# Front of a ViT layer with experts: embedding, q/k and residual products in rounded f32r passes with rests

### What does this kernel compute?

```python
h = patchify(x) @ W + b + pos_emb            # 32 images x 16 patches = 512 tokens, 768 -> 192
q = (h @ Wq.T + bq) * 16**-0.5; k = h @ Wk.T + bk; v = h @ Wv.T + bv
probs = softmax(q @ k.T)                     # per patch and head: over the 32 images, 12 heads of 16
h = layernorm(h + (probs @ v) @ Wout.T + bout)
gates = softmax(h @ Wr + br); top_g, top_i = top_k(gates, 2)
for e in range(8):                           # experts, 192 -> 768 -> 192
    out += w_e * (gelu(h @ W1[e] + b1[e]) @ W2[e] + b2[e])
return layernorm(h + out)                    # all float32
```

### Which lines change?

The embedding and q, k and residual operands are split into a rounded f32r value (ScalarE) and a rest (VectorE). An embedding block is five f32r passes in place of two f32 products: for the first 128 features rounded by rounded, rest of weight by rounded, rounded by rest of x; for the last 64 the rest and the rounded weight lie side by side, so that one pass gives both halves, which are added later. Positions and token bias come in a transfer of their own, are added and split by GpSimd, and enter the sum in two passes against a broadcast one-hot. q/k takes three products for the first 128 features and two for the last 64. The value weights are packed per head parity (96 columns for 192), their result is spread with masks when ScalarE copies it, and the four evictions become two of two parts each. The residuals move ahead of the attention products, and the third q/k product ahead of the scores. Short products on the identity ("warm") are put behind q/k, the values and the attention units.

```diff
             for c in range(KC):
                 sp.dma_start(xw_sb[:, c, :], xw[c]).then_inc(xw_in[c], 16)
+                if c == 2:
+                    sp.dma_start(postok[:, :, 0:E], postok_in).then_inc(pos_here, 16)
...
+            nc.gpsimd.tensor_tensor(pos[:, :], postok[:, 0, :], postok[:, 1, :], ALU.add) \
+                .then_inc(pos_sum, 1)
+            nc.gpsimd.tensor_copy(pos_r[:, :], pos[:, :]).then_inc(pos_hi, 1)
+            nc.gpsimd.tensor_tensor(pos_r[EB:POS_ROWS, :], pos[EB:POS_ROWS, :],
+                                    pos_r[EB:POS_ROWS, :].bitcast(F32), ALU.subtract) \
+                .then_inc(pos_ready, 1)
...
+            for c in range(KC):
+                act.wait_ge(xw_in[c], 16)
+                nc.scalar.copy(xw_hi[:, c, EB:EB + E + TOKENS], xw_sb[:, c, :]) \
+                    .then_inc(xw_hi_ready, 1)
+            act.wait_ge(wqk_here, 16)
+            nc.scalar.copy(wqk_hi[:, :, :], wqk[:, :, :]).then_inc(wqk_hi_ready, 1)
+            act.wait_ge(ha_done, 1)
+            nc.scalar.copy(ha_hi[:, :], bank[0]).then_inc(ha_hi_ready, 1)
+            act.wait_ge(hb_done, 1)
+            nc.scalar.copy(hb[:, :], bank[1]).then_inc(hb_sum, 1)
+            act.wait_ge(ha_lo_ready, 1)
+            nc.scalar.copy(ha[:, :], bank[0]).then_inc(ha_ready, 1)
...
-            exponentials(0)
             for h in range(2):
                 nc.scalar.activation(q_b[EB:P, :, h, :],
...
             def copy_v(i):
                 act.wait_ge(v_done, i + 1)
-                nc.scalar.copy(v_blk[:, 2 * i:2 * i + 2, :].rearrange("p a e -> p (a e)"),
-                               bank[(i + 1) % 4][:, 0:2 * E]).then_inc(v_ready, 1)
+                for h in range(2):
+                    nc.scalar.activation(
+                        v_blk[:, 4 * i:4 * i + 4, :]
+                        .rearrange("p a (r h d) -> p a r h d", h=2, d=HD)[:, :, :, h, :],
+                        bank[1 + i][:, 0:2 * E].rearrange("p (a r d) -> p a r d", a=4, d=HD),
+                        ACT.Identity, scale=col(C_VMASK + h)).then_inc(v_ready, 1)
+            exponentials(0)
             exponentials(1)
+            copy_v(0)
             exponentials(2)
-            copy_v(0)
             copy_v(1)
-            copy_v(2)
-            copy_v(3)
...
+            for c in range(KC):
+                dve.wait_ge(xw_hi_ready, c + 1)
+                nc.vector.tensor_tensor(xw_hi[:, c, 0:EB], xw_sb[:, c, 0:EB],
+                                        xw_hi[:, c, EB:2 * EB].bitcast(F32), ALU.subtract) \
+                    .then_inc(wt_lo_ready, 1)
+                nc.vector.tensor_tensor(xw_lo[:, c, :], xw_sb[:, c, EB:EB + EA + TOKENS],
+                                        xw_hi[:, c, 2 * EB:2 * EB + EA + TOKENS].bitcast(F32),
+                                        ALU.subtract).then_inc(xw_lo_ready, 1)
+            dve.wait_ge(wqk_hi_ready, 1)
+            nc.vector.tensor_tensor(wqk_lo[:, :, :], wqk[:, :, :], wqk_hi[:, :, :].bitcast(F32),
+                                    ALU.subtract).then_inc(wqk_lo_ready, 1)
+            dve.wait_ge(ha_hi_ready, 1)
+            nc.vector.tensor_tensor(ha_lo[:, :], bank[0], ha_hi[:, :].bitcast(F32), ALU.subtract) \
+                .then_inc(ha_lo_ready, 1)
+            nc.vector.tensor_tensor(hb[0:EB, :], bank[1][EB:P, :], hb[0:EB, :], ALU.add) \
+                .then_inc(hb_sum, 1)
+            nc.vector.tensor_copy(hb_r[0:EB, :], hb[0:EB, :]).then_inc(hb_hi_ready, 1)
+            nc.vector.tensor_tensor(hb_r[EB:P, :], hb[0:EB, :], hb_r[0:EB, :].bitcast(F32),
+                                    ALU.subtract).then_inc(hb_lo_ready, 1)
-            embedded(0, ha_done, ha_ready)
-            embedded(1, hb_done, hb_ready)
...
+            for c in range(KC):
+                embed_rounded(c)
+                if c == 4:
+                    positions()
+                if c:
+                    embed_rest(c - 1)
+            embed_rest(KC - 1)
+            pe.wait_ge(wqk_lo_ready, 1)
+            pe.wait_ge(ha_hi_ready, 1)
+            for part in range(2):
+                qk(bank[2 + part], part, 0, wqk_hi, ha_hi, start=True)
+                qk(bank[2 + part], part, 0, wqk_lo, ha_hi)
+            pe.wait_ge(ha_lo_ready, 1)
+            for part in range(2):
+                qk(bank[2 + part], part, 0, wqk_hi, ha_lo)
             pe.wait_ge(ha_ready, 1)
+            qk(bank[0], 2, 0, wqk_hi, ha_hi, start=True)
+            qk(bank[0], 2, 0, wqk_lo, ha_hi)
+            qk(bank[0], 2, 0, wqk_hi, ha_lo)
+            pe.wait_ge(hb_lo_ready, 1)
+            qk_last(bank[2], 0).then_inc(q_done, 1)
+            qk_last(bank[3], 1).then_inc(k_done, 1)
+            qk_last(bank[0], 2).then_inc(tail_done, 1)
+            warm(WARM_QK)
...
             scores(0)
-            qk(bank[0], 2, 1).then_inc(tail_done, 1)
             scores(1)
             pe.wait_ge(wv_here, 16)
             values(0)
+            warm(WARM_VALUES, bank[3])
             pe.wait_ge(tail_ready, 3)
             pe.wait_ge(ssub, 1)
             scores(2)
             values(1)
-            values(2)
-            values(3)
+            warm(WARM_VALUES, bank[3])
...
+            residual(0)
+            residual(3)
+            pe.wait_ge(v_ready, 2)
+            residual(1)
+            pe.wait_ge(v_ready, 4)
+            residual(2)
             pe.wait_ge(ssub, 3)
-            pe.wait_ge(v_ready, 4)
-            pe.wait_ge(fold_ready, 1)
             attend(0, 6)
-            residual(0)
-            residual(1)
+            warm(WARM_ATTEND, bank[5])
             attend(1, 6).then_inc(attn_a_done, 1)
-            residual(2)
-            residual(3)
+            warm(WARM_ATTEND, bank[5])
             attend(2, 4).then_inc(attn_b_done, 1)
```

More of the change, by code:

```diff
@@ L20 @@
 WARM_START = 7
+WARM_QK = 3
+WARM_VALUES = 3
+WARM_ATTEND = 2
 WARM_NORM = 6
@@ L27, with build @@
 C_MASK, C_BVA, C_BVB, C_EPS = 54, 56, 57, 58
-C_ENO, C_BR, C_WR, C_TOKB, C_POS, C_END = 60, 68, 76, 92, 94, 126
-def build(nc, xw, cols_in, wqk_in, wv_in, wout_in, w1, w2, b2, out):
+C_ENO, C_BR, C_WR, C_VMASK, C_END = 60, 68, 76, 92, 94
+def build(nc, xw, cols_in, postok_in, wqk_in, wv_in, wout_in, w1, w2, b2, out):
     E = 192
@@ L62, in build @@
         cols = sb("cols", [P, C_END])
-        wqk = sb("wqk", [P, 2, 2 * E])
-        wv = sb("wv", [P, 2, 2, E])
+        ident_r = sb("ident_r", [P, P], F32R)
+        fold_r = sb("fold_r", [P, EB], F32R)
+        POS_ROWS = EB + PATCHES
+        postok = sb("postok", [POS_ROWS, 2, 2 * P])
+        pos = sb("pos", [POS_ROWS, 2 * P])
+        pos_r = sb("pos_r", [POS_ROWS, 2 * P], F32R)
+        wqk = sb("wqk", [P, 2, 2 * E])
+        wqk_hi = sb("wqk_hi", [P, 2, 2 * E], F32R)
+        wqk_lo = sb("wqk_lo", [P, 2, 2 * E], F32R)
+        wv = sb("wv", [P, 2, 2, E // 2])
+        attn_a = sb("attn_a", [P, 2, 256])
+        attn_b = sb("attn_b", [EB + 1, 2, 256])
         wout = sb("wout", [P, 2, E])
@@ L105, in stage @@
         def stage(scope):
-            return lambda name, shape: scope.enter_context(nc.sbuf_tensor(name, shape, F32))
+            return lambda name, shape, dt=F32: scope.enter_context(nc.sbuf_tensor(name, shape, dt))
         with ExitStack() as embedding:
             of = stage(embedding)
-            xw_sb = of("xw_sb", [P, KC, TOKENS + E])
+            xw_sb = of("xw_sb", [P, KC, E + TOKENS])
+            xw_hi = of("xw_hi", [P, KC, EB + E + TOKENS], F32R)
+            xw_lo = of("xw_lo", [P, KC, EA + TOKENS], F32R)
         with ExitStack() as attention:
             of = stage(attention)
-            hT = of("hT", [P, 2, TOKENS])
+            ha_hi = of("ha_hi", [P, TOKENS], F32R)
+            ha_lo = of("ha_lo", [P, TOKENS], F32R)
+            ha = of("ha", [P, TOKENS])
+            hb = of("hb", [P, TOKENS])
+            hb_r = of("hb_r", [P, TOKENS], F32R)
             q_a = of("q_a", [P, PATCHES, 2, IMGS])
@@ L127, in build @@
             v_blk = of("v_blk", [P, P8, E])
-            attn_a = of("attn_a", [P, 2, 256])
-            attn_b = of("attn_b", [EB + 1, 2, 256])
         h_hi = [sb(f"h_hi{i}", [P, HT, TOKENS], F32R) for i in range(2)]
@@ L137, in build @@
         cols_here = sem("cols_here")
+        pos_zero = sem("pos_zero")
+        pos_here = sem("pos_here")
+        pos_sum = sem("pos_sum")
+        pos_hi = sem("pos_hi")
+        pos_ready = sem("pos_ready")
+        ident_r_ready = sem("ident_r_ready")
+        xw_hi_ready = sem("xw_hi_ready")
+        wt_lo_ready = sem("wt_lo_ready")
+        xw_lo_ready = sem("xw_lo_ready")
+        wqk_hi_ready = sem("wqk_hi_ready")
+        wqk_lo_ready = sem("wqk_lo_ready")
         wqk_here = sem("wqk_here")
@@ L152, in build @@
         hb_done = sem("hb_done")
+        ha_hi_ready = sem("ha_hi_ready")
+        ha_lo_ready = sem("ha_lo_ready")
         ha_ready = sem("ha_ready")
-        hb_ready = sem("hb_ready")
+        hb_sum = sem("hb_sum")
+        hb_hi_ready = sem("hb_hi_ready")
+        hb_lo_ready = sem("hb_lo_ready")
```

(115 more changed lines are left out.)

### What does the profiler show before the change?

The page is one execution under the profiler, slowest core; times in us unless marked ns, Lnnn a source line. Parts: engine busy times, 40 slices in busy tenths (PEclk is TensorE's granted clock), DMA queues, the critical chain, the costliest instruction groups (busy, mean ns, idle before and its releaser), DMA issues.

```text
span 163.3 us, 3402 instructions
## 1 busy us (share of the span) xinstructions
PE 154.0 (94%) x1332; PEld 123.5 (76%) x1332; DVE 87.6 (54%) x181; ACT 81.8 (50%) x134; POOL 62.8 (38%) x42
## 2 busy tenths in 40 slices
PE   6999999599999999999999999999999999999980
PEld 6433476497567878878987997898798799789980
DVE  1003669226635499934870683485088168248573
ACT  3000184456783969307903960970694295089120
POOL 3000014730096009795029307804910960603242
PEclk9999999999999999999999999999999999999998
DMA  4999200032000800082700360080040000000002
GB/s 153 374 411 422 106 4 0 4 112 88 0 0 14 325 4 2 8 307 51 313 0 0 81 251 9 0 304 33 0 144 0 0 0 0 0 4 2 0 24 72
DMA packets 4348, 14.79 MB, mean 91 GB/s; under 512 B 616, under 2 KB 1264, under 8 KB 4336
## 3 DMA queue, kind: packets, MB, share of 16 engines
q1 hardware_dynamic: 4192, 14.56, 24.2%
q10 hardware_dynamic: 144, 0.06, 0.2%
HBM read 14.23 MB, written 0.39 MB: 90 GB/s over the span
## 4 chain that ended last, share of the span: by engine, by line
PE 85%; DVE 6%; ACT 4%; issue 2%; POOL 0%; ACTq 0%; POOLq 0%
PE banks L892 23%; PE banks L855 19%; PE banks L863 10%; PE banks L899 10%; PE banks L699 3%; PE banks L718 3%; PE banks L753 2%; PE banks L692 2%; PE banks L704 2%; PE banks L788 1%; PE banks L738 1%; PE banks L838 1%; PE banks L812 1%; PE banks L925 1%; ACT q_b L355 1%
## 5 line engine op out<-in xcount | busy, mean ns | idle before, releaser
L892 PE MATMUL banks<-w_s,h_hi 128*128 128x384 f32 x192 | 56.9, 364 | 0.4 <-DVE acc L624 0.3
L293 POOL TENSOR_TENSOR w_lo<-raw,w_hi 128x768 fp32r<-128x768 f32 x16 | 31.7, 2001 | 53.8 <-DVE w_hi L438 41.3
L561 DVE TENSOR_TENSOR h_lo<-banks,h_hi 128x512 fp32r<-128x512 f32 x48 | 32.6, 687 | 36.2 <-ACT banks L408 36.2
L406 ACT ACTIVATE h_hi<-banks,cols 128x512 fp32r<-128x512 f32 x48 | 34.3, 714 | 28.9 <-PE banks L863 28.8
L899 PE MATMUL banks<-w_s,h_lo 128*128 128x192 f32 x192 | 43.8, 255 | 0.0
L892 PEld LDWEIGHTS banks<-w_s,h_hi 128*128 128x128 f32 x192 | 34.5, 189 | 3.7 <-issue 2.2
L899 PEld LDWEIGHTS banks<-w_s,h_lo 128*128 128x128 f32 x192 | 36.1, 190 | 0.0
L408 ACT ACTIVATE banks<-banks,cols 128x512 f32<-128x512 f32 x48 | 33.1, 690 | 0.0
L299 POOL TENSOR_TENSOR w_s<-raw,w_s 128x1152 fp32r<-128x1152 f32 x8 | 21.3, 2666 | 6.6 <-DVE w_s L442 6.6
L624 DVE SCALAR_TENSOR_TENSOR acc<-banks,gate,acc 128x384 f32<-128x384 f32 x28 | 17.2, 614 | 4.9 <-PE banks L892 4.8
L855 PE MATMUL banks<-xa_hi,w_hi 128*128 128x512 f32 x48 | 19.5, 406 | 0.2 <-ACT xa_hi L393 0.2
(11 more groups left out here) (114 smaller groups left out, 158.4 us busy)
## 6 DMA issues: line engine op xcount, KB each, us to landing
raw<-in_w_dram SPq DMA_DIRECT2D x8, 768.0 KB, 5.8
raw<-in_w_dram SPq DMA_DIRECT2D x8, 576.0 KB, 3.8
xw_sb<-in_xw_dram SPq DMA_DIRECT2D x6, 352.0 KB, 4.9
wqk<-in_wqk_dram SPq DMA_DIRECT2D x1, 384.0 KB, 6.8
wv<-in_wv_dram SPq DMA_DIRECT2D x1, 384.0 KB, 7.3
out_dram<-y_out SPq DMA_DIRECT2D x4, 96.0 KB, 1.6
wout<-in_wout_dram SPq DMA_DIRECT2D x1, 192.0 KB, 8.8
cols<-in_cols_dram ACTq DMA_DIRECT2D x1, 63.0 KB, 3.7
```

The costliest lines, as they stand in the source:

```text
L293: nc.gpsimd.tensor_tensor(w1_lo[slot][:, part], raw1[slot][:, part], w1_hi[slot][:, part].bitcast(F32), ALU.subtract) \
L406: nc.scalar.activation(h_hi[par][:, tile, :], src, ACT.Gelu, bias=bias) \
L561: nc.vector.tensor_tensor(h_lo[par][:, t, :], bank[t], h_hi[par][:, t, :].bitcast(F32), ALU.subtract) \
L892: return pe.matmul(b[:, 0:2 * E], h_hi[par][:, t, tok], w2_s[par][:, t, :, :].rearrange("p a e -> p (a e)"), start=start, stop=stop, skip_ ...
```

### What were the times without the change?

| | before |
|---|---|
| time, median of 3 | 164.96 us (164.61 to 170.3) |
| profiled execution, its time | 165.15 us |
| its span | 163.3 us |
| granted TensorE clock, mean | 0.996 |
| PE busy | 154.0 us (94%) |
| PEld (weight loads) busy | 123.5 us (76%) |
| DVE / ACT / POOL busy | 87.6 / 81.8 / 62.8 us |
| chain that ended last | PE 85%, DVE 6%, ACT 4%, issue 2% |
| embedding, L699 and L704 | PE busy 6.0 and 3.2 us |
| q and k, L718 | PE busy 5.7 us |
| values, L753, x128 | PE busy 5.6 us |

### What was expected?

TensorE was taken to set the pace nearly everywhere (busy 94% of the span, 85% of the chain). Projections beginning 3.8 us earlier, all behind shifting unchanged, gave 165 - 3.8 = 161.1 us as written, range 159.4 to 163.4.

### Faster or slower?

Change in run time: +1.3%.

| | before | changed, 4 executions | changed, 12 later ones |
|---|---|---|---|
| median | 165.15 us | 167.36 us | 165.98 us |
| all | 164.61 to 170.3 | 166.8, 167.09, 167.62, 171.18 | 164.64 to 168.21 |
| ratio to before | | 1.0134 [1.008, 1.0187] | 1.0055 [1.002, 1.0089] |
| profiled: time, span, mean clock | 165.15, 163.3 us, 0.996 | 167.09, 165.3 us, 0.979 | 165.5, 163.7 us, 0.989 |

The ratio leaves out the executions that lie clearly above the fastest of their kernel; the medians count all. The change makes the kernel slower, by 0.5 to 1.3%. The forecast was 161.1 us.

The account below looks back on a forecast made before the run.

Parts of the forecast that it names:

- Everything behind shifts as it is, TensorE-bound.: From the projections to the end: all stages unchanged, only begun 3.8 us earlier, giving 161.1 us.
- the way to a loss: Embedding stretched by VectorE's rests and TensorE's waits, clock lowered by gaps, issue gap moved: 166 to 168 us; over 2% slower: 0.07.
- The front's gain, 3.8 us: Up to the projections: attention follows the softmax, its products done at about 31 against 34.84, so projections begin 3.8 us earlier.
- The start: Embedding to q: embedding ends at 13.1 to 13.2 against 13.6, q at about 16.8 against 16.46; cost 0.3 us.
- The kind of chain: Between embedding and last q product: new ScalarE and VectorE passes of 0.6 to 0.7 us each stand in sequence.
- The values: Value products before attention: same count, half the columns, 3 to 3.5 us for about 5.5; evictions about 2 us earlier.
- falls elsewhere on the path: Issue gap of 1.43 us, before inside the attention products, lands elsewhere on the path; part of the 166 to 168 us case.

### Why was the prediction wrong?

The kernel was forecast to gain 3.8 us (to 161.1 us; the sum, 165 less 3.8, gives 161.2) and lost 0.8 to 2.2 us (165.98 us median in twelve executions, 167.36 in the four before them).

**Main cause.** Two things came together. The larger share of the miss is the front, the part ahead of the experts: it gained 0.8 us in place of 3.8, and 2.1 us of the missing 3.0 are the short products on the identity ("warm") that the change adds between its stages. With these left out (and the router products spread, in both) the kernel took 161.51 us for 164.4. The rest is the TensorE clock. The changed kernel runs a stretch behind the router's block of eight products, 8 columns each, at half clock. In the first profile it lasted from 49.3 to 56.1 us, expert passes started 0.43 us apart for 0.23, and the part from first expert pass to end took 123.4 us for the 120.6 of before: 2.8 us lost. With the same instructions and the router products spread over the expert passes the clock stayed full in the profile, the experts began at the same time (41.9 us), and the span fell from 165.3 to 161.9 us. Of these 3.4 us, 2.8 are the clock's; 0.6 us the spreading gained in the kernel before too, whose expert part fell from 120.6 to 120.0 us, both at full clock. Over all executions the spreading moved the ratio to the kernel before from 1.0055 [1.002, 1.0089] to 0.9954 [0.9918, 0.9989], and ten of ten executions ended below 164.9 us, where ten of 16 of the changed kernel were above 166.3. The small gain that was left turned into a loss by the fall. That the change would be a gain without it isn't shown: the four executions of the changed kernel with a nearly full clock took 164.64 to 165.45 us, no less than the kernel before with one (164.58 to 165.42).

**"Everything behind shifts as it is, TensorE-bound."** This step failed. The experts did begin 0.8 us earlier, with the same instructions behind them, but from first expert pass to end it took 123.4 us for 120.6 (121.9 in a second profile). "TensorE-bound" was read as "at the same speed". The forecast did name a lower clock as the way to a loss, with 166 to 168 us, and 167.36 lies in that range by luck: it laid the fall to gaps in the embedding, whose steady passes came at full clock. The clock fell where TensorE is counted busy all the time.

**The front's gain, 3.8 us, was mis-sized: it was 0.8.** The sum had no term for the added warm products. They stand in program order, so they cost nothing only where TensorE would wait longer than they take. Between the attention units it would not: in the changed kernel the third unit's turned probabilities were ready at 31.69 us, while TensorE was busy with warm products until 32.42. Leaving out these four alone made the front 1.1 us shorter. With all of the added ones left out the front took 26.4 us for 28.5, from the rounding of the finished embedding to the first expert pass, and the ratio to the kernel before was 0.981 [0.9746, 0.9874]. That is 2.1 us of the missing 3.0 us.

**The start.** An end of the embedding at 13.1 to 13.2 us was forecast, and it was 13.5. q was forecast at 16.8 us and came at 17.62, 1.2 us later than before. The kind of chain was right, but four passes were named (rounding, rest, sum of the halves, rest again), and five stood one behind the other: rounding, rest, sum, rounding again and rest again began at 13.50, 14.12, 14.84, 15.57 and 16.02 us. The unnamed one, rounding again, takes 0.45 us, and the later end of the embedding another 0.3. ScalarE's rounding of the first block (forecast until 5.4 us, measured 5.1) and the passes every 0.23 us came as forecast.

**The values.** 3 to 3.5 us were forecast for all 128 passes in place of 5.5. They took 3.4 us (0.78 + 1.02 + 1.60). But an issue gap of 1.16 us fell into them and warm products of 0.86 us behind their first half, so that the third unit's scores began at 24.97 us and not at the 23.23 us of before. The softmax of that unit ended at 31.7 us, where 29.8 was forecast and 30.0 was measured before. The sum had no term for such a gap; that the gap "falls elsewhere on the path" stood only in the forecast's way to a loss, and that part came true (1.16 and 0.74 us).

**What stays open.** Why the block brings the fall in one execution and not in another, and whether the few columns or the frequent change of weights does it. Both fronts have the router block and both lose clock in some executions: 9 of 25 and 6 of 23 executions of the kernel before were above 166.9 us. Every traced execution with the new front and the block had the fall at the router (four of four, three different kernels), and none of the two with the old front. An earlier block alone isn't it: the old front with two projection products less began the experts 1.4 us earlier, and its clock stayed full there in the one profile (163.46 to 164.2 us in seven of ten). Spreading the router doesn't protect the rest of the kernel: with it, and the warm products between the attention units left out, one of four executions still took 166.96 us at a mean clock of 0.979.

What the issue gaps wait for isn't shown by an experiment, but the traces point at the loading of instructions. In the changed kernel one transfer of 0.02 MB on the instruction queue (q8) starts at 20.45 us and another at 31.38, and the gaps end at 23.09 and 33.80. In the eleven traces TensorE has 22 issue gaps of over 0.3 us between 22 and 37 us. Of these 19 end 2.3 to 2.7 us after such a transfer starts, and the other three, all in the old front, end 0.1 us after ScalarE's last copy of the values. Other transfers of this kind have no gap behind them.

On the fall the Trainium skill has a rule, in "TensorE: Matmul & The Clock Gate", Part 1: the clock is gated to 1.2 GHz unless the engine was busy of late, and the look at it is free-running: "it doesn't reset when your kernel starts". The runs fit the second half: the same kernel lost 2.8 us in one execution and 1.3 in another, and the fall began at 49.3 us in one and 51.0 in the other. The page's advice, in "Why this matters for your kernels", is to avoid idle gaps between bursts of products; here the clock fell without any gap in the busy record just before it, since PE was counted busy for 1.00 of each us from 42 us on.

### What carries over to other kernels?

Read the granted clock by stage, and spread products that change weights for a few columns among wide ones: here that added no instruction and was worth 1%, of which 0.6 us came without any change of the clock. Put a warm product only where the trace shows a wait longer than it, and count it in the sum, since it stands in the way of all that is behind it in the queue. A gain at the front reaches the end only if what follows runs at the same clock, so time several executions before the sign of a 1% change is believed.

### What did the runs show of the hardware?

- The clock can halve while PE counts as busy all the time: in the changed kernel at 49.3 us, behind 2 us of products of 8 columns each, and for 6.8 us.
- The granted clock of the windows doesn't tell of the start. In the kernel before, the first 14 passes of 128 columns (1.5 to 4.9 us) took 3.36 us, 0.24 each, with a granted clock of 1.00 shown; the same passes at 37 us took 1.50 us for 12, 0.125 each. The trace has no record of the clock before 5.05 us there, and in the eleven traces the first one begins at 4.4 to 7.3 us.
- Issue gaps of 0.4 to 1.4 us in TensorE's stream of small products move with the program: at 31.3 us before, at 21.9 and 33.1 us after, and at 22.3, 26.1 and 30.6 us without the warm products. In the eleven traces 19 of 22 such gaps end 2.3 to 2.7 us after a transfer on the instruction queue starts.
